# Four gated cross-attention layers: the opening rebuilt, with the maximum across partitions on VectorE and only the first chunk's keys and queries ahead of the scores

### What is the reference?

```python
def xattn(query, key, value, Wq, bq, Wk, bk, Wv, bv, Wo, bo):      # layer one; the others add masks or drop biases
    q, k, v = (proj(t, W, b) for t, W, b in ((query, Wq, bq), (key, Wk, bk), (value, Wv, bv)))   # split in 16 heads
    attn = softmax(einsum('bhqd,bhkd->bhqk', q, k) / sqrt(8), axis=-1)
    return einsum('bhqk,bhkd->bhqd', attn, v).reshape(B, S, D) @ Wo.T + bo

x = x + tanh(g_xattn[0]) * xattn0(layernorm(x), ctx, ctx, ...)
x = x + tanh(g_ffn[0])   * experts(layernorm(x), ...)              # 8 experts, 2 chosen, and a shared one
x = x + tanh(g_xattn[1]) * xattn1(layernorm(x), ctx, mask, ...)
x = x + tanh(g_ffn[1])   * quantised_mlp(layernorm(x), ...)
x = x + tanh(g_xattn[2]) * xattn2(layernorm(x), ctx, ctx, mask, ...)
x = x + tanh(g_ffn[2])   * fixed_point_mlp(layernorm(x), ...)
x = x + tanh(g_xattn[3]) * xattn3(ctx, layernorm(x), mask, ...)    # queries from x, keys and values from ctx
x = x + tanh(g_ffn[3])   * int8_product(layernorm(x), ...)
```

### What was edited?

The maximum across partitions of the attention's ten magnitudes is formed on VectorE with 32x32 transposes, reductions and copies between quarters of the partitions; GpSimd keeps the all-reduce of the experts' magnitudes. The load of `x` is issued ahead of the context's, and GpSimd issues the constant rows of the scratch tensors and the mask loads later, in two parts for `kscr`. In front of layer one's scores stand the key and query projections of chunk 0 and the products for the keys of chunk 1 and the values of chunk 0; the queries of chunk 1, the keys of chunks 2 and 3 and the values of chunks 1 to 3 move into the steps of its attention. The low parts of six attention weights are formed on GpSimd. In layer one the values and keys for layer two and the expert maxima and splits get later steps, and the loads of the expert weights stand at other places of the sync queue. A store of a chunk sends its high parts before its low part is there. Values leave the bank in one VectorE instruction per chunk instead of four, in another layout of `VAF`, in all layers. In layer four the last inverse root moves from step 11 to step 4. The diff is cut to its core.

```diff
-T_STEP = {2: 9, 3: 21}
-Q_STEP = {2: 13, 3: 25}
-
-V_STEP = {c: 5 + c for c in range(NC)}
-K_STEP = {0: 17, 1: 29, 2: 37, 3: 41}
+T_STEPS = [{1: 0, 2: 9, 3: 21}] + [{2: 9, 3: 21}] * (NL - 1)
+Q_STEPS = [{1: 2, 2: 13, 3: 25}] + [{2: 13, 3: 25}] * (NL - 1)
+
+V_STEPS = [{0: 49, 1: 53, 2: 57, 3: 61}] + [{c: 5 + c for c in range(NC)}] * (NL - 1)
+K_STEPS = [{0: 33, 1: 37, 2: 41, 3: 45}] + [{0: 17, 1: 29, 2: 37, 3: 41}] * (NL - 1)
+
+OWN_V = {1: 1, 2: 3, 3: 5}
+OWN_K = {2: 17, 3: 29}
 
 Q_PUT = {2: 6, 3: 9}
-K_PUT = {0: 7, 1: 10, 2: 12, 3: 13}
-
-EXPERT_STEPS = [4, 6, 8, 10, 22, 24]
+K_PUTS = [{0: 11, 1: 12, 2: 13, 3: 14}] + [{0: 7, 1: 10, 2: 12, 3: 13}] * (NL - 1)
+OWN_PUT = {2: 7, 3: 10}
+
+EXPERT_STEPS = [10, 14, 18, 22, 26, 30]
+EXPERT_WEIGHTS = [38 + 3 * k // 2 for k in range(2 * NE + 1)]
...
-    return NC + 2 * NC * L + (c if c < 3 or L == NL - 1 else 4)
+    return (1, 3, 4, 6)[c] if L == 0 else NC + 2 * NC * L + (c if c < 3 or L == NL - 1 else 4)
 
 
 def key_job(L, c):
 
-    return c if L == 0 else NC + 2 * NC * (L - 1) + (3, 5, 6, 7)[c]
+    if L < 2:
+        return (0, 2, 5, 7)[c] if L == 0 else 2 * NC + c
+    return NC + 2 * NC * (L - 1) + (3, 5, 6, 7)[c]
...
             sp.dma_start(WRAW, a["watt"]).then_inc(ld_w, 16)
+            sp.dma_start(X[:], a["x"]).then_inc(ld_x, 16)
             sp.dma_start(CRAW, a["ctx_t"]).then_inc(ld_ctx, 16)
             sp.dma_start(COLS[:], a["cols"]).then_inc(ld_small, 16)
             sp.dma_start(ROWS[:], a["rows"].partition_broadcast(P)).then_inc(ld_small, 16)
             sp.dma_start(DB[:], a["down_b"]).then_inc(ld_small, 16)
-            sp.dma_start(X[:], a["x"]).then_inc(ld_x, 16)
...
+                dst = scr.rearrange("(m r) (g t) -> r m g t", r=4, g=NG)
+                sp.wait_ge(p_sum, job + 1)
+                for row in (0, 2) if side == "k" else (0, 1):
+                    sp.dma_start(dst[row], PJH[:, job % 2, :]).then_inc(p_put[job % 2], 16)
                 sp.wait_ge(p_lo, job + 1)
-                dst = scr.rearrange("(m r) (g t) -> r m g t", r=4, g=NG)
-                for row, part in enumerate((PJH, PJL, PJH) if side == "k" else (PJH, PJH, PJL)):
-                    sp.dma_start(dst[row], part[:, job % 2, :]).then_inc(p_put[job % 2], 16)
+                sp.dma_start(dst[1 if side == "k" else 2], PJL[:, job % 2, :]).then_inc(p_put[job % 2], 16)
...
-            for c in range(NC):
-                put_keys(0, c)
-            load_experts(0)
-            load_experts(1)
+            put_keys(0, 0)
...
                     sp.wait_ge(scr_init, 32)
-                wait_written(key_job(L, NC - 1))
+                else:
+                    sp.wait_ge(scr_rest, 16)
+                wait_written(key_job(L, 0 if L == 0 else NC - 1))
                 for b in range(BC):
                     load(L, b, "k")
                 put_queries(L, 0)
                 wait_written(query_job(L, 0))
                 sp.wait_ge(zeroed, ZEROED[L])
                 load(L, 0, "q")
-                put_queries(L, 1)
-                for b in range(1, BC):
-                    load(L, b, "q")
                 if L == 0:
-                    load_experts(2)
-                    load_experts(3)
+                    load(L, 1, "q")
+                    put_keys(0, 1)
+                    for b in range(2, BC):
+                        load(L, b, "q")
+                    load_experts(0)
+                    put_queries(L, 1)
+                    load_experts(1)
+                else:
+                    put_queries(L, 1)
+                    for b in range(1, BC):
+                        load(L, b, "q")
                 for b in range(BC, NB):
                     c, i = divmod(b, BC)
                     if chunk_at(Q_PUT, b) is not None:
                         put_queries(L, chunk_at(Q_PUT, b))
-                    if chunk_at(K_PUT, b) is not None and L < NL - 1:
-                        put_keys(L + 1, chunk_at(K_PUT, b))
+                    if L == 0 and chunk_at(OWN_PUT, b) is not None:
+                        put_keys(0, chunk_at(OWN_PUT, b))
+                    if chunk_at(K_PUTS[L], b) is not None and L < NL - 1:
+                        put_keys(L + 1, chunk_at(K_PUTS[L], b))
 
                     sp.wait_ge(st_done, units0 + 4 * (b - BC + 1))
                     if i == 0:
-                        wait_written(query_job(L, c))
+                        wait_written(stack_job(0, c) if L == 0 else query_job(L, c))
                     load(L, b)
-                    if L == 0 and b in (BC, BC + 1):
-                        load_experts(b)
+                    if L == 0 and b < 2 * BC:
+                        load_experts(b - 2)
...
-            for scr, name, n in ((qscr, "q_const", 4 * NC), (kscr, "k_const", 4 * NL * NC)):
+            def constant_rows(scr, name, n, landed):
                 dst = scr.rearrange("c (j i r) t -> r (c j) i t", j=4, r=4)[3]
-                pool.dma_start(dst, a[name].rearrange("(o r) t -> o r t", o=1).to_broadcast((n, DK, NG * CT))
-                               ).then_inc(scr_init, 16)
-            pool.dma_start(MKI[:], a["mask1"]).then_inc(ld_mask, 16)
-            pool.dma_start(MK8W[:], a["mask3"]).then_inc(ld_mask, 16)
+                pool.dma_start(dst, a[name].rearrange("(o r) t -> o r t", o=1).to_broadcast((4 * n, DK, NG * CT))
+                               ).then_inc(landed, 16)
...
             pool.dma_start(SEL[:], a["select"]).then_inc(ld_sel, 16)
+            constant_rows(kscr[0:NC], "k_const", NC, scr_init)
+            constant_rows(qscr, "q_const", NC, scr_init)
             order(pool.memset(NHL[:], 0.0))
...
-            pool.wait_ge(am_local, 1)
-            pool.partition_all_reduce(AMR[:, 0:A_UP], AM[:, 0:A_UP], P, ABSMAX).then_inc(am_all, 1)
+            pool.wait_ge(w_hi, 9)
+            for m in (1, 2, 3, 5, 6, 7):
+                ins = pool.tensor_scalar(WRAW[:, m, :], WRAW[:, m, :], SC[:, m:m + 1], 1.0, ALU.mult, ALU.mult)
+            order(ins)
+            pool.tensor_tensor(WAL[:, 1:4, :], WRAW[:, 1:4, :], WAH[:, 1:4, :], ALU.subtract).then_inc(w_rest, 1)
+            pool.tensor_tensor(WAL[:, 5:8, :], WRAW[:, 5:8, :], WAH[:, 5:8, :], ALU.subtract).then_inc(w_rest, 1)
+
+            constant_rows(kscr[NC:NL * NC], "k_const", (NL - 1) * NC, scr_rest)
...
-            pe.wait_ge(ident, 2)
-            pe.wait_ge(w_lo, 9)
-            pe.wait_ge(ctx_lo, NC)
-            for c in range(NC):
-                keys(0, c, bank[c])
...
-                    pe.wait_ge(sel_wide, 1)
-                if L not in FRONTED:
+
+                    pe.wait_ge(ctx_lo, 1)
+                    pe.wait_ge(w_lo, 1)
+                    keys(0, 0, bank[2])
+                    pe.wait_ge(ident, 2)
+                    transposes(0, 0, bank[6])
+                    pe.wait_ge(w_lo, 2)
+                    queries(0, 0, bank[4])
+                    pe.wait_ge(ctx_lo, 2)
+                    keys(0, 1, bank[3])
+                    pe.wait_ge(w_lo, 3)
+                    values_of(0, 0, bank[5])
+                elif L not in FRONTED:
                     for c in range(2):
                         transposes(L, c, bank[6 + c])
-                    if L == 0:
-                        pe.wait_ge(p_sum, NC)
                     for c in range(2):
                         queries(L, c, bank[4 + c])
-                if L == 0:
-                    for c in range(NC):
-                        values_of(0, c, bank[c])
-                pe.wait_ge(p_sum, query_job(L, 1) + 1)
-                if L == 0:
-                    pe.wait_ge(v_out, NB)
+                if L > 0:
+                    pe.wait_ge(p_sum, query_job(L, 1) + 1)
...
+                    if L == 0 and n == ST_LAG:
+
+                        pe.wait_ge(sel_wide, 1)
+                        pe.wait_ge(p_sum, query_job(0, 1) + 1)
...
+                    c = chunk_at(OWN_V, n)
+                    if c is not None and L == 0:
+                        if c == 1:
+                            pe.wait_ge(p_sum, query_job(0, 0) + 1)
+                            pe.wait_ge(ctx_lo, NC)
+                        else:
+                            pe.wait_ge(v_out, c - 1)
+                        values_of(0, c, bank[5 - c % 2])
+                    c = chunk_at(V_STEPS[L], n)
                     if c is not None and L < NL - 1:
-                        if c >= 2:
-                            pe.wait_ge(v_out, NB * (L + 1) + BC * (c - 1))
-                        values_of(L + 1, c, bank[5 + c % 2])
-
-                    c = chunk_at(T_STEP, n)
+                        if L == 0:
+                            pe.wait_ge(on_done, batches0 + (n - T_LAG) // 4 + 1)
+                        elif c >= 2:
+                            pe.wait_ge(v_out, NC * (L + 1) + c - 1)
...
+            def front():
+                act.wait_ge(scales, 1)
+                context_hi(0)
+                weights_hi(4)
+                weights_hi(0)
+                for c in range(1, NC):
```

(156 more changed lines are left out.)

57 lines of the change are left out of this document (28 added, 29 removed).

### What did one profiled run look like?

How to read it: one execution, slowest core, us unless ns; L and a number is a source line. 1 busy time by engine, 2 the same in 40 slices (tenths; PEclk the granted TensorE clock), 3 DMA queues, 4 the chain that set the end, 5 groups by cost and what they waited for, 6 DMA issues and landing times.

```text
span 943.4 us, 23240 instructions
## 1 busy us (share of the span) xinstructions
PE 702.2 (74%) x9148; PEld 551.8 (58%) x9148; DVE 697.9 (74%) x1843; ACT 520.7 (55%) x931; POOL 110.5 (12%) x100
## 2 busy tenths in 40 slices
PE   0135889879999999959988665999987304599971
PEld 0024777646777777748766454888963104378751
DVE  1478877778779898887886874666667998677758
ACT  0321668669999999927645422555444512256540
POOL 3103026500000000014240000000001120000000
PEclk9966999979999999999999786999997756799995
DMA  7052523010000001023320002122210000222201
GB/s 286 17 179 90 148 68 80 14 24 1 2 2 2 24 2 35 2 93 80 97 58 14 17 1 56 46 71 72 54 25 0 0 0 1 56 61 65 48 2 44
DMA packets 90093, 45.68 MB, mean 48 GB/s; under 512 B 73017, under 2 KB 87522, under 8 KB 89602
## 3 DMA queue, kind: packets, MB, share of 16 engines
q1 hardware_dynamic: 88482, 39.27, 15.1%
q0 software_dynamic: 1504, 4.94, 1.4%
HBM read 30.53 MB, written 16.39 MB: 50 GB/s over the span
## 4 chain that ended last, share of the span: by engine, by line
PE 52%; DVE 24%; issue 10%; ACT 5%; SPq 4%; DMA 3%; POOL 1%; DVEq 0%; POOLq 0%; ACTq 0%
PE bank L543 6%; PE bank L676 6%; PE bank L545 6%; PE bank L544 6%; PE bank L602 5%; PE bank L663 5%; PE bank L664 5%; SPq L384 2%; PE bank L711 2%; DVE NM L1349 2%; DMA SQ<-qscr 2%; PE bank L891 2%; PE bank L872 2%; PE bank L601 2%; PE bank L691 1%
## 5 line engine op out<-in xcount | busy, mean ns | idle before, releaser
L1035 ACT ACTIVATE PR<-bank 128x512 f32<-128x512 f32 x256 | 151.4, 592 | 156.4 <-PE bank L664 155.7
L1349 DVE TENSOR_REDUCE NM<-bank 128x4 f32<-128x512 f32 x256 | 173.1, 679 | 53.5 <-PE bank L602 52.4
L663 PE MATMUL bank<-SQ,SK 128*128 128x128 f16 x1024 | 156.2, 223 | 0.4 <-ACT PR L1035 0.4
L664 PE MATMUL bank<-NHL,SELW 128*128 128x128 f16 x1024 | 156.0, 222 | 0.0
L602 PE MATMUL bank<-SK,SQ 128*128 128x128 f16 x1024 | 117.4, 231 | 24.0 <-DMA SQ<-qscr 17.4
L121 DVE SCALAR_TENSOR_TENSOR REGION<-REGION,HS 128x512 f16<-128x512 f32 x144 | 104.2, 762 | 27.8 <-ACT REGION L1064 26.6
L1057 ACT ACTIVATE REGION<-bank,EXPERTS 128x512 f32<-128x512 f32 x144 | 108.3, 779 | 6.1 <-PE bank L545 5.3
L602 PEld LDWEIGHTS bank<-SK,SQ 128*128 128x128 f16 x1024 | 84.3, 105 | 44.8 <-issue 23.0
L663 PEld LDWEIGHTS bank<-SQ,SK 128*128 128x128 f16 x1024 | 102.4, 100 | 2.0 <-ACT PR L1035 1.0
L543 PE MATMUL bank<-REGION 128*128 128x128 f16 x576 | 99.5, 220 | 4.4 <-DVE REGION L121 4.1
L664 PEld LDWEIGHTS bank<-NHL,SELW 128*128 128x128 f16 x1024 | 102.3, 100 | 0.2
(11 more groups left out here) (278 smaller groups left out, 1457.6 us busy)
## 6 DMA issues: line engine op xcount, KB each, us to landing
SK<-kscr SPq DMA_DIRECT2D x64, 128.0 KB, 2.6
SQ<-qscr SPq DMA_DIRECT2D x256, 32.0 KB, 2.2
kscr<-PJH SPq DMA_DIRECT2D x32, 128.0 KB, 2.1
qscr<-PJH SPq DMA_DIRECT2D x32, 128.0 KB, 2.1
REGION<-up_w_in SPq DMA_DIRECT2D x3, 768.0 KB, 4.6
REGION<-down_w_in SPq DMA_DIRECT2D x3, 768.0 KB, 5.9
kscr<-k_const_in POOLq DMA_DIRECT2D x1, 2048.0 KB, 17.6
kscr<-PJL SPq DMA_DIRECT2D x16, 128.0 KB, 2.1
```

The source lines that it names most:

```text
L663: pe.matmul(dst[:, cols], SK[:, slot, cols], SQ[:, slot, j, cols], start=L != 2, stop=False)
L664: mm = pe.matmul(dst[:, cols], SELW[:, NG * j + g, :], NHL[:, b % 2, :], start=False, stop=True)
L1035: act.activation(PR[:, m % 4, :], bank[2 + m % 2][:], ACT.Exp, scale=float(DK) ** -0.5).then_inc(exp_done, 1)
L1349: dve.tensor_reduce(NM[:, b % 2, 4 * j:4 * j + 4], bank[n % 2][:].rearrange("p (g t) -> p g t", g=NG), AX.X, ALU.max, negate=True).then_in ...
```

### How long did it take before?

| what | before |
|---|---|
| median of 3 runs | 943.02 us (942.72 to 943.04) |
| profiled execution, its own time | 945.32 us |
| its span in the profile | 943.4 us |
| mean granted TensorE clock | 0.899 of full speed |
| TensorE matmul busy | 702.2 us (74%) |
| VectorE busy | 697.9 us (74%) |
| ScalarE busy | 520.7 us (55%) |
| GpSimd busy | 110.5 us (12%) |
| chain that ended last | TensorE 52%, VectorE 24%, "issue" 10%, ScalarE 5%, sync queue 4%, DMA 3% |

### What was expected?

The prediction took one chain in the opening, with scales waiting for GpSimd's all-reduce, to set the time there. It summed 943 - 30 (opening) + 6 (layer one's attention) + zero (moved root) = 919 us, between 908 and 932.

### What happened to the run time?

The edit saved 3.2% of the run time.

The changed kernel takes 913.80 us (median, 911.53 to 914.41), the kernel before beside it 942.87: a ratio of 0.9675, with an interval of 0.9645 to 0.9706. That is 30.6 us of 943 less. The forecast was 919 us, between 908 and 932.

The account below looks back on a forecast made before the run.

Parts of the forecast that it names:

- 30 us for the opening: Opening: taking GpSimd out of the chain brings the first scores from 69.8 to near 39.5 us, 30 us sooner.
- 6 us given back behind it: Layer one's attention: moved key, query and value chunks and their stores cost 6 us, somewhat relieved by two other edits.
- Scales at about 19 us: Opening: context maximum at 14 us, some sixteen VectorE operations of about 0.2 us, then scales at about 19, 15 us sooner.
- 12.5 us from the scales to the first queries' low part: Opening: less work between scales and first queries, 12.5 us instead of 27.8, low part ending near 31.5 us.
- 8.1 us from there to the first scores, as before: End of the opening: storing and loading take 8.1 us from the queries' low part, so first scores start near 39.5 us.
- rightly placed on the path to the end: Opening: scales wait for GpSimd's all-reduce, which starts at 31.91 us; the change takes GpSimd out of this chain.
- the two reliefs: Layer one's attention: expert maxima spread out and values in one instruction per chunk somewhat relieve the 6 us; no separate size.
- The thin front: Opening: fewer context chunks, weight splits, projections, statistics and normalising before the first queries; 12.5 us instead of 27.8.
- The root of layer four: Layer four: the moved root is the same work seven steps earlier, with an effect of zero.
- The way to the other side: Layer one's three chunk boundaries each wait some 10 us for stores and loads, giving 946 us; chance of slower 0.04.

### Why the time was forecast rightly and the sum behind it was not

The main cause of the measured 30.6 us is that the first scores start 22.9 us earlier, and that VectorE no longer holds up the first ten units of layer one's attention, where the lead grows by 8.9 us more. Of the 22.9 us, 10.7 come from scales that no longer wait for GpSimd's all-reduce, and the rest from less work between the scales and the scores. (An attention runs in 64 units; VectorE's row maximum of a unit follows TensorE's scores.) What the lead loses later in layer one and gains behind it nearly cancels. Three parts of the change are enough for nearly all of it: the maximum across partitions on VectorE, the experts' maxima moved out of the first steps, and the values written in one instruction per chunk. With these three alone the kernel before fell to 0.9698 of its time, 28.5 us; the whole change gave 0.9672 beside it. The forecast of 919 us lay 5 us from the 913.8 measured, but two of its terms were mis-sized, in opposite directions: 30 us for the opening, measured 22.9, and 6 us given back behind it, measured 8.4 us gained. That the sum came near is in part luck.

**The opening was forecast to bring the first scores 30 us earlier, to 39.5 us; they came at 46.35, 22.9 us earlier than the 69.28 of before** (the forecast had 69.8 from a window that cut off the first ones). Its steps:

- *Scales at about 19 us.* Measured 23.20. The context's maximum ended at 12.90 us, 1.1 earlier than assumed, but the small VectorE operations took 8.7 us instead of some 3.2. The copies among them waited for GpSimd: a copy of 128x10 elements took 5.12 us under GpSimd's copy into SELW and its zero fill of SQ, which ended at 21.57 us, and 0.17 us when those were moved away; with the fills at GpSimd's start the kernel took 907.45 us, 0.9589 of the time before. The forecast priced each operation alone (the last scale's 0.21 us) and did not ask what GpSimd did beside it. This is the step of the opening that failed. The Trainium skill says in "SBUF — State Buffer", section "SBUF: two separate sides", that a VectorE operation in a two-port mode and a GpSimd operation cannot share one port pair: whichever starts first holds it for its whole instruction, and the other blocks. The 5.12 us against 0.17 agree with it; the mode itself no run shows.
- *12.5 us from the scales to the first queries' low part.* Measured 23.20 to 35.30, 12.1 us. Right.
- *8.1 us from there to the first scores, as before.* It was 7.6 before, by the 69.28; measured after, 11.05. GpSimd's 1.5 MB of constant rows for later layers were issued at 38.12 us, between the first loads of SQ, whose median rose to 5.5 us; with that transfer held back until after the first scores it was 2.1, and the first row maximum came 2.5 us earlier.

**The maximum across partitions was rightly placed on the path to the end.** Moved to VectorE alone, it made the kernel before 18.9 us faster (ratio 0.9800): the last scale fell from 33.91 to 15.74 us, and the 16.5 us of lead at the first row maximum were still 17.4 at unit 63. Put back on GpSimd in the changed kernel it cost only about 6 us (last scale at 30.54 instead of 23.20), because there the copies waited for the same fills of GpSimd that the all-reduce stood behind before.

**Layer one's attention was forecast to give 6 us back; the attention and all behind it gained 8.4 more** (the lead grew from 22.9 us at the first row maximum to 31.3 at the end of the span). This step failed by its sign. Between units 32 and 63 the lead does fall by 32.4 - 26.2 = 6.2 us, but that it equals the forecast's 6 is luck. The forecast charged layer one's own moved projections and their stores and loads (it counted three key chunks in the attention; two are there). These projections take places that layer two's had before, end before unit 32, and up to there cost nothing that shows: against the kernel with only the three parts, the changed kernel leads by 4.0 us at the first row maximum and by 4.3 at unit 32. What is paid behind unit 32 is layer two's keys and values, which layer one's pushed to later steps: 6.0 us more of TensorE, in steps that it fills to 91%. And the two reliefs, which the forecast named in half a sentence and booked at next to nothing, were worth more:

- *The experts' maxima.* The chain before had them as 1.74 us of VectorE, and the forecast took them as work that is merely moved. Of the 8.9 us that the lead grows in the first ten units, 8.6 come between units 5 and 10 (77.64 to 92.49 us before, 54.52 to 60.72 after). There VectorE set the pace before: it worked without a gap from 78.23 to 90.04 us. TensorE's granted clock was lower before, too, 0.66 of full speed from 70.6 to 92.5 us against 0.87 from 47.7 to 60.7 after, but VectorE waited for nothing in that stretch, so the clock did not set its pace. The timeline before, and then after, between two row maxima (NM):

```profile
78.84 1.11 DVE L1206 SCALAR_TENSOR_TENSOR VAF<-bank,DK_,ROWS 128x128 f32<-128x128 f32 x4
79.87 1.74 DVE L1223 TENSOR_REDUCE AM<-REGION 128x3 f32<-128x1536 f32 x1
81.53 0.34 DVE L1321 TENSOR_SCALAR REGION<-X,MV,RSTD 128x128 f32<-128x128 f32 x1
81.78 0.68 DVE L1349 TENSOR_REDUCE NM<-bank 128x4 f32<-128x512 f32 x1
```

```profile
55.72 0.74 DVE L1302 SCALAR_TENSOR_TENSOR VAF<-bank,DK_,ROWS 128x512 f32<-128x512 f32 x1
56.38 0.34 DVE L1415 TENSOR_SCALAR REGION<-X,MV,RSTD 128x128 f32<-128x128 f32 x1
56.63 0.69 DVE L1443 TENSOR_REDUCE NM<-bank 128x4 f32<-128x512 f32 x1
```

  Operations of 3.2 us stood between these two row maxima, and 1.1 us stand between these two now. With the experts' maxima and splits alone moved out of the dense steps, the kernel before gained 5.3 us, and of the 6.55 us of lead at unit 10 nothing was lost: 8.24 at unit 32, where all six maxima are done, and 7.79 at unit 63.
- *Values in one instruction.* 0.74 us instead of 1.11 per chunk, in sixteen chunks, is 5.9 us of VectorE. With four instructions again, the changed kernel took 9.4 us more (0.9775 against 0.9675). Part of it is the dense steps at the start of a layer: there the values stand between row maxima. What the rest is stays open. In the profile, 5.1 us of it are lost in the attention of layer two, where the granted clock over the first 26 us was 0.80 of full speed, against 0.87 to 1.00 in six profiles with one instruction. Four instructions alone do not explain that: the other three profiled kernels with four have 0.93 there, and need 111.1 to 112.0 us from the first row maximum of layer two to its last exponential, against 115.3 in this one and 109.5 to 110.9 with one.

**The thin front, for which the forecast took the larger share of the opening's gain, did shorten the opening, but it and the smaller parts around it add nothing to the time that these runs can show.** With all keys, all values and two query chunks left in front, and the three other parts done, the kernel took 916.09 us (0.9698, interval 0.9658 to 0.9738) against 914.70 (0.9672, interval 0.9642 to 0.9702). From the last scale to the first row maximum the changed kernel takes 24.5 us and the kernel without the thin front 36.8: 12.3 us shorter. Of these, 8.3 were lost again ahead of the scales, which came at 23.20 us instead of 14.91: the context landed 2.3 us later behind `x`, and the small copies met GpSimd's fills. The 4.0 us left at the first row maximum went behind unit 32, where TensorE is the limit. So the thin front is not worthless as such: with the fills at GpSimd's start the changed kernel's ratio of 0.9589 (0.9551 to 0.9628) lies clear below the 0.9698. What it is worth by itself stays open, since no run has the fills moved and the front left thick.

**The root of layer four moved from step 11 to step 4 was forecast to cost nothing; the profiles put it at about one us.** At step 4 it stands between two row maxima, with 789.48 to 791.87 us for its twelve small operations in the profile after. From the first row maximum of layer four to that of unit 16 the six profiled kernels with the root at step 4 take 21.0 to 21.9 us, the four with it at step 11 take 19.7 to 19.9; up to the last exponential the means are 95.5 and 94.3. The two groups differ in other parts of the change too, and no run moved the root alone.

**The way to the other side, a wait for stores and loads at each chunk boundary, did not come.** The waits of TensorE after, 55 to 160 us (us in total, times, longest):

```profile
PE bank L626 <- DVE NM L1443: 4.2, 6, 1.5
PE bank L757 <- DVE X L1480: 3.9, 4, 2.2
PE bank L750 <- DVE VAF L1302: 1.6, 4, 0.4
```

No load of SQ is among them; the one wait for it in layer one stands ahead of the first scores.

### What carries over to other kernels?

A gain at the start of a pipeline reaches the end when nothing is added later, as the maximum alone showed; work moved from the front into a full loop pushes other work on, and where that lands on an engine that is full it is paid again, so look at the limit of the stretch that receives it before counting the front as gain. Work moved out of steps where its engine sets the pace, into steps where it does not, is a gain and not a shift. Before pricing a chain of small VectorE copies, look at what GpSimd runs beside them, and move its fills to a time when VectorE waits for loads; a reordering that makes the copies meet the fills can eat much of what it saves, here 8.3 of 12.3 us.

### What was not expected of the hardware?

- A VectorE copy that waits for GpSimd can lose more than once: the 5.12 us copy started while GpSimd's copy into SELW ran (16.23 to 18.11 us) and ended only behind the fill of SQ that followed at 18.07. A 32x32 transpose on VectorE, started at 16.24 us beside the same GpSimd copy, took 0.21 us, as without it.
- One transfer of 1.5 MB on GpSimd's queue held up loads of 32 KB on the sync queue until it was done: eight of them had a median of 5.5 us beside it and 2.1 without it. In the kernel with the fills moved away it was issued at 31.77 us and landed at 40.10, and the seven loads of SQ issued meanwhile took 5.3 to 7.5 us. When it was held back until the first scores, two stores of 128 KB took 6.6 us in their place.
